# Up weights of each expert block by DMA from DRAM, in place of a resident table and a ScalarE copy

**Trace summary.** The page is one execution under the profiler, slowest core; times in us unless marked ns, Lnnn a source line. Parts: engine busy times, 40 slices in busy tenths (PEclk is TensorE's granted clock), DMA queues, the critical chain, the costliest instruction groups (busy, mean ns, idle before and its releaser), DMA issues. The chain is left out here.

```text
span 722.0 us, 12448 instructions
## 1 busy us (share of the span) xinstructions
PE 537.7 (74%) x2614; PEld 289.4 (40%) x2615; DVE 596.3 (83%) x1188; ACT 406.2 (56%) x824; POOL 473.6 (66%) x366
## 2 busy tenths in 40 slices
PE   7757576787867877679686677756669989699960
PEld 4212122233223223223232322312258888699960
DVE  3698998999999999999999998899935666266645
ACT  3545464765575567666577554552436566377730
POOL 0175756757699599788869958755824747566650
PEclk8778886987898999896799787865869999899985
DMA  7969586595684857758578485566011223222209
GB/s 173 277 168 245 139 244 151 141 213 146 160 206 111 226 139 193 171 130 219 130 187 209 102 234 124 120 178 148 16 37 52 72 62 89 71 58 60 61 29 349
DMA packets 71622, 105.41 MB, mean 146 GB/s; under 512 B 13977, under 2 KB 65022, under 8 KB 71456
## 3 DMA queue, kind: packets, MB, share of 16 engines
q1 hardware_dynamic: 61376, 91.19, 49.6%
q0 software_dynamic: 7584, 9.21, 4.6%
q10 hardware_dynamic: 2624, 4.58, 1.8%
HBM read 81.18 MB, written 16.02 MB: 135 GB/s over the span
## 5 line engine op out<-in xcount | busy, mean ns | idle before, releaser
L469 POOL TENSOR_TENSOR hc_all<-state_all,C 128x996 f32<-128x996 f32 x128 | 272.7, 2132 | 140.5 <-DVE state_all L1076 97.8
L1076 DVE TENSOR_TENSOR_SCAN state_all<-decay,psum 128x498 f32<-128x498 f32 x256 | 300.5, 1177 | 6.0 <-ACT decay L697 3.9
L697 ACT ACTIVATE decay<-spreadt,acol 128x496 f32<-128x496 f32 x256 | 178.3, 706 | 136.3 <-DMA spreadt<-steps 79.3
L1364 PE MATMUL psum<-S_dx,spreadr 128*128 128x498 f32 x256 | 162.3, 650 | 99.5 <-DVE state_all L1076 56.0
L1055 DVE TENSOR_TENSOR psum<-psum,B 128x498 f32<-128x498 f32 x256 | 168.3, 662 | 13.2 <-PE psum L1364 12.9
L1364 PEld LDWEIGHTS psum<-S_dx,spreadr 128*128 128x128 f32 x256 | 55.5, 220 | 239.5 <-DVE state_all L1076 141.6
L1262 PE MATMUL psum<-hc_all,gath 128*32 128x498 f32 x512 | 87.6, 766 | 21.3 <-POOL hc_all L469 21.1
L448 POOL DMA_INDIRECT queue<-staged,seats x64 | 82.9, 1295 | 16.3 <-issue 11.6
L1442 PE MATMUL psum<-moe_all,hT 128*128 x560 | 78.1, 284 | 2.2 <-issue 1.4
L1432 PE MATMUL psum<-hT 128*128 128x128 f32 x560 | 77.7, 284 | 2.4 <-ACT hT L673 2.0
L1442 PEld LDWEIGHTS psum<-moe_all,hT 128*128 128x128 f32 x560 | 70.5, 198 | 7.0 <-issue 6.9
(11 more groups left out here) (177 smaller groups left out, 640.0 us busy)
## 6 DMA issues: line engine op xcount, KB each, us to landing
spreadt<-steps SPq DMA_DIRECT2D x256, 249.0 KB, 4.8
xg<-queue SPq DMA_DIRECT2D x70, 65.0 KB, 1.9
steps<-dt SPq DMA_DIRECT2D x16, 249.0 KB, 2.8
S_dx<-dx_lo SPq DMA_DIRECT2D x32, 124.5 KB, 2.2
S_dx<-dx_hi SPq DMA_DIRECT2D x30, 124.5 KB, 2.3
moe_all<-w_down SPq DMA_DIRECT2D x8, 320.0 KB, 6.3
moe_all<-w_up SPq DMA_DIRECT2D x1, 2064.0 KB, 7.5
moe_all<-results SPq DMA_DIRECT2D x8, 256.0 KB, 6.6
```

Source lines behind the costliest of these rows:

```text
L469: nc.gpsimd.tensor_tensor(hc_all[:, (i % 8) * TOK:(i % 8 + 2) * TOK].rearrange("p (g n) -> p g n", g=2), state_all[:, i % 4:i % 4 + 2, :], ...
L697: nc.scalar.activation(decay[i % 4][:, :, 1:LENGTH], spreadt[i % AHEAD][:, :, 1:LENGTH], ACT.Exp, scale=acol[:, layer, group(i):group(i) + ...
L1076: nc.vector.tensor_tensor_scan(state[i % 4], decay[i % 4][:].rearrange("p b t -> p (b t)"), bank(DX + i % 4), 0.0, ALU.mult, ALU.add).then ...
L1364: nc.tensor.matmul(bank(DX + i % 4), spreadr[:, g % 8, :], S_dx[par][:, g // 8, :], start=True, stop=True).then_inc(rep_dx, 1)
```

**Starting point.**

| what | value |
|---|---|
| time, median of 3 runs | 723.42 us (721.98 to 724.17) |
| profiled execution, its own time | 723.83 us |
| its span | 722.0 us |
| busy: PE, DVE, ACT, POOL | 537.7, 596.3, 406.2, 473.6 us |
| L688, ScalarE's copy of up weights, x70 | 43.6 us, 624 ns each |
| L1432 and L1442, up and down matmuls, x560 each | 77.7 and 78.1 us, 284 ns each |
| L482, GpSimd's stores, x36 and x34 | 35.8 and 34.0 us |
| load of `w_up`, once, 2064 KB | issued at 14.46 us, 7.5 us to landing |
| load of a block's rows, x70, 65 KB | 1.9 us to landing |

**Computes.**

```python
h = tok(x, W, pos_embed)                   # 16 sequences, 249 patches of 64 samples, 128 channels
h = h + attn(layernorm(h), ...)            # two layers of a linear scan with 128 x 16 states, f32
h = h + moe(layernorm(h), ...)             # 3984 tokens, 8 experts, hidden 512, the best 2 of each token

# moe
probs = softmax(xf @ Wr + br)
vals, idx = top_k(probs, 2)
y = sum_e cw_e * (relu(xf @ W1[e] + b1[e]) @ W2[e] + b2[e])
```

**Modification.** The resident load of `w_up` and ScalarE's copies are gone. SyncE reads the block's expert from the table too, and loads its up weights and biases (258 KB) from DRAM behind the rows, on the same queue. `up_w` has four buffers. A load waits until both relus of the block four before are done, where it waited for that block's transposition and for the copy of its places. TensorE waits for the weights' arrival and, by itself, for the relus of two blocks before. ScalarE's loop covers four blocks in place of two.

```diff
-        up_w = lay(hT, 768, UP)
+        up_w = [up_all[:, b, :] for b in range(4)]
...
-            sp.wait_ge(rest_in, 32)
-            sp.dma_start(up_all[:], w_up).then_inc(moe_in, 16)
...
             def load(m, b, free, written=None):
+                which = slice(m, m + 1) if isinstance(m, int) else bass.ds(m, 1)
+                row = sp.value_load(table[0:1, 0, which], min_val=0, max_val=QUEUE_ROWS - 128)
+                e = sp.value_load(table[0:1, 1, which], min_val=0, max_val=EXPERTS - 1)
                 if written is not None:
                     sp.wait_ge(scattered, written)
                 if free is not None:
-                    sp.wait_ge(turned, free)
-                    sp.wait_ge(goes_ready, free)
+                    sp.wait_ge(relu_a, free)
+                    sp.wait_ge(relu_v, free)
                 sp.dma_start(xg[b][:], queue[bass.ds(row, 128), :]).then_inc(xg_in[b], 16)
+                sp.dma_start(up_w[b], w_up[:, bass.ds(e, 1), :].rearrange("p e n -> p (e n)")).then_inc(up_in[b], 16)
...
-            def copy_up(m, b):
-                e = act.value_load(table[0:1, 1, m:m + 1] if isinstance(m, int) else table[0:1, 1, bass.ds(m, 1)],
-                                   min_val=0, max_val=EXPERTS - 1)
-                if not early(m, 2):
-                    act.wait_ge(relu_a, m - 1)
-                    act.wait_ge(relu_v, m - 1)
-                nc.scalar.copy(up_w[b][:], up_all[:, bass.ds(e, 1), :].rearrange("p e n -> p (e n)")).then_inc(up_copied, 1)
...
-            def turn(m, b):
-                copy_up(m + 1, 1 - b)
-                copy_x(1 - b, m + 2)
-                relus(b, m + 1)
+            def turn(m, q):
+                copy_x(1 - q % 2, m + 2)
+                relus(q % 2, m + 1, q)
...
-            def up(b, m):
+            def up(q, m, nth):
+                b = q % 2
                 pe.wait_ge(xT_ready, m + 1)
-                pe.wait_ge(up_copied, m + 1)
+                pe.wait_ge(up_in[q], 16 * nth)
+                if not early(m, 2):
+                    pe.wait_ge(relu_a, m - 1)
+                    pe.wait_ge(relu_v, m - 1)
```

More of the change, by code:

```diff
@@ L146, in audio_tower @@
         ysb = [hT[:, 256 + b * CHANNELS:256 + (b + 1) * CHANNELS] for b in range(4)]
-        up_w = lay(hT, 768, UP)
-        hid = [v.rearrange("p (f m) -> p f m", f=FCH) for v in lay(hT, 768 + 2 * UP, FCH * 128)]
+        up_w = [up_all[:, b, :] for b in range(4)]
+        hid = [v.rearrange("p (f m) -> p f m", f=FCH) for v in lay(hT, 768, FCH * 128)]
         yb = moe_all[0:CHUNK, 0:TILES * TOP * CHUNKS * CHANNELS].rearrange("p (t j k d) -> p t j k d", t=TILES, j=TOP, k=CHUNKS)
@@ L203, in audio_tower @@
         t_step, t_cols, t_rows, t_ready = (sem(n) for n in ("t_step", "t_cols", "t_rows", "t_ready"))
+        up_in = [sem(f"up_in{b}") for b in range(4)]
         xg_in = [sem(f"xg_in{b}") for b in range(4)]
         goes_set = sem("goes_set")
-        turned, xT_ready, goes_ready, up_copied = (sem(n) for n in ("turned", "xT_ready", "goes_ready", "up_copied"))
+        turned, xT_ready, goes_ready = (sem(n) for n in ("turned", "xT_ready", "goes_ready"))
         up_done, relu_a, relu_v, down_done, y_biased, y_ready = (sem(n) for n in ("up_done", "relu_a", "relu_v", "down_done", "y_biased", "y_ready"))
@@ L673, in copy_x, with relus @@
                 nc.scalar.copy(xT[b][:], bank(POST, 128)).then_inc(xT_ready, 1)
-            def relus(b, n):
+            def relus(b, n, q):
                 act.wait_ge(up_done, n)
@@ L678, in relus @@
                     ins = nc.scalar.activation(hid[b][:, f, :], up_out(b, f), ACT.Relu,
-                                               bias=up_w[b][:, HIDDEN + f:HIDDEN + f + 1])
+                                               bias=up_w[q][:, HIDDEN + f:HIDDEN + f + 1])
                 ins.then_inc(relu_a, 1)
-            def copy_up(m, b):
-                e = act.value_load(table[0:1, 1, m:m + 1] if isinstance(m, int) else table[0:1, 1, bass.ds(m, 1)],
-                                   min_val=0, max_val=EXPERTS - 1)
-                if not early(m, 2):
-                    act.wait_ge(relu_a, m - 1)
-                    act.wait_ge(relu_v, m - 1)
-                nc.scalar.copy(up_w[b][:], up_all[:, bass.ds(e, 1), :].rearrange("p e n -> p (e n)")).then_inc(up_copied, 1)
             def slot(h, layer, after, project, embed, route=(None,) * 4):
@@ L725, in slot @@
                     if at["table"] and i == 12:
-                        act.wait_ge(moe_in, 16 * (1 + EXPERTS))
+                        act.wait_ge(moe_in, 16 * EXPERTS)
                         act.wait_ge(t_ready, 1)
-                        copy_up(0, 0)
-                    if at["table"] and i == 15:
-                        copy_up(1, 1)
                     if embed is not None:
@@ L805, in _ @@
             copy_x(1, 2)
[L806 to L813, removed]
+            relus(0, 1, 0)
+            for m in range(1, 24):
+                turn(m, m % 4)
+            with act.Fori(6, BLOCKS // 4) as j:
+                for q in range(4):
+                    turn(4 * j + q, q)
+            turn(BLOCKS - 2, (BLOCKS - 2) % 4)
+            relus(1, BLOCKS, (BLOCKS - 1) % 4)
             for b in range(4):
@@ L1101, in _ @@
             run_slots(dve, slot)
-            dve.wait_ge(moe_in, 16 * (1 + EXPERTS))
+            dve.wait_ge(moe_in, 16 * EXPERTS)
             dve.wait_ge(t_ready, 1)
@@ L1113, in relus @@
                     ins = nc.vector.tensor_scalar(hid[b][:, f, :], up_out(b, f),
-                                                  up_w[b][:, HIDDEN + f:HIDDEN + f + 1], 0.0, ALU.add, ALU.max)
+                                                  up_w[q][:, HIDDEN + f:HIDDEN + f + 1], 0.0, ALU.add, ALU.max)
                 ins.then_inc(relu_v, 1)
@@ L1134, in turn @@
             def turn(m, q, nth, is_last=False):
-                relus(q % 2, m + 1)
+                relus(q % 2, m + 1, q)
                 if not early(m, 1):
@@ L1426, in turn_x @@
                 nc.tensor.transpose(bank(POST, 128), xg[q][:, 0:CHANNELS], ident[:]).then_inc(turned, 1)
-            def up(b, m):
+            def up(q, m, nth):
+                b = q % 2
                 pe.wait_ge(xT_ready, m + 1)
-                pe.wait_ge(up_copied, m + 1)
+                pe.wait_ge(up_in[q], 16 * nth)
+                if not early(m, 2):
+                    pe.wait_ge(relu_a, m - 1)
+                    pe.wait_ge(relu_v, m - 1)
                 for f in range(FCH):
                     ins = nc.tensor.matmul(up_out(b, f),
-                                           up_w[b][:, 128 * f:128 * (f + 1)], xT[b][:], start=True, stop=True)
+                                           up_w[q][:, 128 * f:128 * (f + 1)], xT[b][:], start=True, stop=True)
                 ins.then_inc(up_done, 1)
@@ L1479, in beside, with turn @@
                     turn_table(1, PRE)
-            def turn(m, q, nth):
-                up(q % 2, m)
+            def turn(m, q, here, nth):
+                up(q, m, here)
                 if isinstance(m, int):
@@ L1492, in quad @@
                 for q in range(4):
-                    turn(4 * j + q, q, j + 1 if q < 3 else j + 2)
+                    turn(4 * j + q, q, j + 1, j + 1 if q < 3 else j + 2)
             pe.wait_ge(r_htok, TILES - 1)
@@ L1503, in _ @@
                 quad(j)
-            turn(BLOCKS - 2, 0, BLOCKS // 4 + 1)
-            turn(BLOCKS - 1, 1, None)
+            turn(BLOCKS - 2, (BLOCKS - 2) % 4, BLOCKS // 4 + 1, BLOCKS // 4 + 1)
+            turn(BLOCKS - 1, (BLOCKS - 1) % 4, BLOCKS // 4 + 1, None)
             down(1, BLOCKS - 1)
```

**Forecast.** SyncE was to bound the expert blocks at 2.3 us each: about 7 us more behind the stop at 622 us, 4 and 2 us before it, less two gains, plus a little for landings, gave +11 us: 734 us, range 723 to 745 us.

**After the run.** Run time went up by 3.4%.

| | before | after |
|---|---|---|
| median | 723.79 us (4 runs) | 748.73 us (4 runs, 745.58 to 749.98) |
| ratio, 95% interval | 1 | 1.0339 [1.0313, 1.0364] |
| span of the profiled execution | 722.0 us | 743.8 us |
| first load of rows issued | 528.12 us | 525.45 us |
| load of block 36 issued | 623.00 us | 629.85 us |

The change makes the kernel 24.9 us slower. The profiled executions differ by 21.8 us only, as that of the changed kernel came to its first load 2.7 us sooner. The diff above leaves out the two old lines that read the block's row: that read was there before, and only the read of the expert is new.

The account below looks back on a forecast made before the run.

Parts of the forecast that it names:

- SyncE becomes the limit: Expert blocks: SyncE's own work, 2.3 us a block, exceeds the 1.985 us a block took before, so SyncE sets the pace.
- The strongest alternative: SyncE's second read overlaps the first, a block costs it under 1.98 us, and the kernel takes about 721 us.
- SyncE's time for a block: SyncE's work for each expert block: 1.25 us as before plus 1.05 us for second read and issue, 2.3 us.
- From the load of block 36 to the last store, 7 us more: Behind the stop at 622 us: 33 intervals of 2.3 us, 76 plus some 9 us, against 65 + 12.7 us before.
- The load of block 36 comes 4 + 2 us later: Before the stop at 622 us: perhaps 4 us from eight loads beside padding stores, 2 us from the earlier blocks.
- The first 28 blocks: The blocks before the padding stores at 583 to 622 us: they push the stop back by 2 us.
- The eight loads between the padding stores: From 583 to 622 us: eight loads with 1.05 us more each push the stop back by perhaps 4 us.
- A gain of 0.5 to 1 us from the table's load at the start: Kernel start: the 2,064 KB load goes, which gains 0.5 to 1 us.
- A gain of about 1 us from ScalarE's copy: First 36 blocks: removing ScalarE's copy of 0.62 us, mostly hidden behind TensorE's matmuls and GpSimd's stores, gains about 1 us.
- slower landings: Expert blocks: a little added to the sum for loads landing slower than the 1.9 us of the rows' load.

**Why the prediction had the cause right and the size wrong.**

The main cause of the outcome is that SyncE's own instructions for one block, with a second read from the table and a second transfer to issue, grew from 1.29 to 2.46 us, 2.49 us with the turns of its loop, past the 1.97 us in which TensorE works a block off. With the read of the expert alone taken away from SyncE, and every byte of traffic kept, the kernel took 721.99 us in place of 748.73 us. With the traffic of the weights taken away and the read kept, it took 748.95 us in one run.

- **SyncE becomes the limit: right.** In place of 51.9 us it waits 0.6 us for free buffers, and everything behind it follows its pace. The strongest alternative, that the second read would overlap the first, did not come: the two stand one behind the other, 0.65 us each.
- **SyncE's time for a block, 1.25 us for the old part + 1.05 us for the new = 2.3 us: this is the step that failed, by its size.** Measured are 1.29 us for the old part (read 0.65, waits 0.12, issue 0.52) and 1.17 us for the new (0.65 + 0.52), and on average 0.03 us for the loop. The trace of the kernel before had said so: a load came to 1.35 us, with one of its reads drawn out to 0.42 us in place of 0.27 us, and a padding store, which is one read and one issue like the new part, to 1.18 us. The prediction put 1.05 us for the new part without a reason. As the pace before was 1.97 us, the error of 0.19 us is over a third of the overrun of 0.52 us.
- **From the load of block 36 to the last store, 7 us more: too small for that reason.** The 33 intervals took 82.3 us and not 76, the way from the last load to the last store 9.6 us (9 predicted), together 91.9 against 77.8 us before: 14.1 us more.
- **The load of block 36 comes 4 + 2 us later: too small, only in part for that reason.** From the first load to that of block 36 it took 104.4 us against 94.9, 9.5 us more, and 11.0 us in the run with the traffic taken away. The first 28 blocks, for which 2 us were forecast, cost 3.3 us (5.1 us in that run): they had gone at 2.43 us a block, so that 2.3 us would have fitted in and 2.49 us does not. The eight loads between the padding stores, for which 4 us were forecast, cost 6.2 us (5.9 us). Eight times 1.17 us are 9.4 us, of which about a third was hidden and not half. Part of what hid it is seen: SyncE's wait of 4.1 us for the last scatters in the kernel before shrank to one of 1.1 us for the padding stores.
- **A gain of 0.5 to 1 us from the table's load at the start: not seen.** In the kernel before with this load moved into the third slot the first scan started 0.1 us sooner and the first load of rows was issued 0.2 us sooner. The time, 0.9994 [0.9963, 1.0025] of that before, is too coarse to tell 1 us.
- **A gain of about 1 us from ScalarE's copy: not seen.** With SyncE relieved, the kernel without this copy takes 0.9988 [0.9961, 1.0016] (read of the expert taken away) and 1.0022 [0.9991, 1.0053] (read and load given to ScalarE's queue) of the time before. In the last stage TensorE is busy for 43.99 of 44 us in the first of these, as it was for 19.98 of 20 us before: there the copy of 0.62 us lay beneath it. The first 36 blocks, where the gain was put, took 94.6 us from first load to that of block 36 against 94.9 us, but with more work on SyncE, so that up to 1 us remains open.

The way from +11 to +24.9 us is thus some 7 us in the last 34 blocks, 3.5 to 5 us before them, and 1.5 to 2 us for the two gains that weren't seen. A little was put down to slower landings; the profile has no landing times for these transfers, and the run without the traffic leaves no room for them.

**What to carry to other kernels.**

An engine that only issues transfers has a time for each piece of work like any other: add up reads, register work, waits and issues between two of its issues in a stretch where it doesn't wait, and hold that against the pace of the block. Here one read of a number from a table (0.65 us) cost more than the issue of a 258 KB transfer (0.52 us), so moving a computed choice onto a queue counts its read first. Taking away a copy that lies beneath another engine's work gave nothing that the runs can tell; what it is replaced with can still cost, if it lands on a queue with too little slack. Another queue with room takes it for little: with the read and the load on ScalarE's queue the kernel took 1.0022 [0.9991, 1.0053] of the time before.

**What the hardware showed beyond that.**

- The DMA engines carried 196 GB/s in the blocks with a share of 0.72, with transfers of 65 and 258 KB and indirect stores of 128 rows, and TensorE didn't wait for them: it was busy for 43.99 of 44 us. This is with the read of the expert taken away from SyncE; the changed kernel's 153 GB/s was no limit.
- The chain of waits can name the wrong engine where two run in step. Behind 640 us it named TensorE with gaps of "issue", one of 0.44 us, while the engine that never waited for a buffer there was SyncE. The gaps were TensorE's read of the expert, which came into sight once the loads of rows ran only 1.9 to 2.6 us ahead of the transpositions, in place of 4.9 to 5.6 us.
- SyncE, while it bound, showed only 0.67 us of DMA issues in 2.49 us of the timeline, as reads and register work aren't drawn there. The Trainium skill's "Perfetto Trace Analysis", section "Optimizing DMA Performance", tells an issuing engine that binds by a track that is solid with DMA slices and names large descriptors as what then matters. Here the track was filled to 27%, and with the weights' transfers cut from 258 to 2 KB the issue still lasted 0.33 us and the pace stayed; the measurement decides.
- The start can differ by 2.3 us with nothing changed that bears on it: in two kernels with the same code up to there, the changed one and that with the traffic of the weights taken away, the first scan started at 25.97 us with a granted clock of 1.00 over the first 20 us, and at 28.29 us with one of 0.83. The clock isn't all: with the weights' loads on ScalarE's queue it started at 26.59 us with 0.78.
